# Window attention: order of the first weights, the deal of the next inputs over three steps, and the wait of the scores

### What is the reference?

```python
x = x + _L0_attn_ref(_layernorm(x, axis=-1), Wq, bq, Wk, bk, Wv, bv, Wo, bo)

def _L0_attn_ref(x, Wq, bq, Wk, bk, Wv, bv, Wo, bo):
    # 16 heads of 32, 2 groups of keys and values, windows of 64 rows that start every 32
    q = (xp @ Wq + bq).reshape(B, Lp, H, D).transpose(0, 2, 1, 3)
    k = (xp @ Wk + bk).reshape(B, Lp, G, D).transpose(0, 2, 1, 3)
    v = (xp @ Wv + bv).reshape(B, Lp, G, D).transpose(0, 2, 1, 3)
    ...
    scores = jnp.einsum('brgnqd,bgnkd->brgnqk', qg, kw) * scale
    attn = jax.nn.softmax(scores, axis=-1)
    og = jnp.einsum('brgnqk,bgnkd->brgnqd', attn, vw)
    ...
    return o @ Wo + bo
```

### What does the change do?

The weights of keys and values are loaded ahead of the query weights, into a buffer of their own, and split between the transposes of the first batches. The first K waits for those two alone, and the first Q for the query weights. The output weights are split behind the first step of the first turn; in that turn W goes to the second step. In every turn the transposes of the next inputs (N) move from two in the second step and two in the third to two, one and one in the first three steps. The scores of a turn's first step wait, for each half of the heads, only for the queries of that half.

```diff
@@ -149,13 +149,14 @@
     KQ = [("K", 0)] + [("Q", m) for m in range(KC)]
     HEAD = [[("N", s) for s in range(TB)] + KQ]
     FULL = [
-        [("V", 0), ("O", 0), ("A", 0), ("W", 0), ("W", 1), ("M", 0)],
-        [("O", 1), ("N", 0), ("A", 1), ("M", 1), ("N", 1)],
-        [("O", 2), ("N", 2), ("A", 2), ("M", 2), ("N", 3)],
+        [("V", 0), ("O", 0), ("A", 0), ("W", 0), ("W", 1), ("M", 0), ("N", 0), ("N", 1)],
+        [("O", 1), ("A", 1), ("M", 1), ("N", 2)],
+        [("O", 2), ("A", 2), ("M", 2), ("N", 3)],
         [("O", 3), KQ[0], ("A", 3)] + KQ[1:] + [("M", 3)],
     ]
-    FIRST = [[f for f in fs if not (f[0] == "A" and s < 1 or f[0] == "O" and s < 2 or f[0] == "M" and s < 3)]
+    FIRST = [[f for f in fs if not (f[0] == "A" and s < 1 or f[0] == "O" and s < 2 or f[0] == "M" and s < 3 or f[0] == "W")]
              for s, fs in enumerate(FULL)]
+    FIRST[1] = [("W", 0), ("W", 1)] + FIRST[1]
     LAST = [[f for f in fs if f[0] not in "NKQ"] for fs in FULL]
     TAIL = [[("O", 0), ("A", 0), ("M", 0)], [("O", 1), ("M", 1)], [("M", 2)]]
     fills = Fills(HEAD, FIRST, FULL, LAST, TAIL, TURNS, 4)
@@ -166,6 +167,7 @@
 
         return next((n for n, f in enumerate(fs) if f[0] == "A"), len(fs) - 1)
 
+    KV_BEHIND = [1, 2]
     HALVED = "KQVWANM"
 
     def back(turn, s, n):
@@ -231,8 +233,9 @@
         ps_t = [bank(f"ps_t{u}") for u in range(2)]
         ps_f = [bank(f"ps_f{n}") for n in range(4)]
 
-        w_in = [sem(f"w_in{n}") for n in range(4)]
+        w_in = [sem(f"w_in{n}") for n in range(3)]
         w_hi, w_lo, b_in = sem("w_hi"), sem("w_lo"), sem("b_in")
+        kv_in, kv_hi, kv_lo = sem("kv_in"), sem("kv_hi"), sem("kv_lo")
         ident_done, power_ready, zeroed = sem("ident"), sem("power"), sem("zeroed")
         xa_in = [sem(f"xa_in{s}") for s in range(TB)]
         xr_in = [sem(f"xr_in{s}") for s in range(TB)]
@@ -262,19 +265,16 @@
                                [dst[:, a, n * half:(n + 1) * half, :] for a in (HI, LO)], half))
         kv = 2 * D
         kv_src = [(w.rearrange("(c p) n -> p c n", p=P), (j, e)) for j, w in enumerate((Wk, Wv)) for e in range(2)]
-        N_KV = 2
-
-
-        rooms = [stage[:, 0, :], stage[:, 1, :], h2[:].rearrange("t n c -> t (n c)"),
-                 probs[:].rearrange("t u h k -> t (u h k)")]
+
+        rooms = [stage[:, 0, :], stage[:, 1, :], hs[:].rearrange("p n c t -> p (n c t)")[:, 0:half * C]]
         ROOMS = len(rooms)
-
-        def staged(n, c):
-            return rooms[n % ROOMS].rearrange("p (c n) -> p c n", c=c)
-
-
-        plan = [stages[0], stages[1], "kv", stages[2], stages[3]]
-        KQ_PLAN = 3
+        kv_raw = h2[:].rearrange("p n (c k) -> p n c k", c=KC)
+
+        def staged(n):
+            return rooms[n % ROOMS].rearrange("p (c n) -> p c n", c=half)
+
+        plan = stages
+        Q_PLAN = 2
 
         PARTS = {name: ((name, HI), (name, LO), (f"{name}_raw", 0)) for name in ("wq", "xT", "wk", "wv")}
 
@@ -346,14 +346,11 @@
                 for s in range(TB):
                     load_xa(Turn(0), s, None)
                 def load_w(n, what):
-                    if what == "kv":
-                        for src, (j, e) in kv_src:
-                            at = staged(n, 2 * KC)[:, j * KC:(j + 1) * KC, e * kv:(e + 1) * kv]
-                            sp.dma_start(at, src).then_inc(w_in[n % ROOMS], 16)
-                    else:
-                        sp.dma_start(staged(n, half), what[0][0][0]).then_inc(w_in[n % ROOMS], 16)
-
-                for n, what in enumerate(plan[:ROOMS]):
+                    sp.dma_start(staged(n), what[0][0][0]).then_inc(w_in[n % ROOMS], 16)
+
+                for src, (j, e) in kv_src:
+                    sp.dma_start(kv_raw[:, j, :, e * kv:(e + 1) * kv], src).then_inc(kv_in, 16)
+                for n, what in enumerate(plan[:Q_PLAN]):
                     load_w(n, what)
                 for c in range(KC):
                     sp.dma_start(bqs[:, c:c + 1], bq[c * P:(c + 1) * P].rearrange("(p a) -> p a", a=1)) \
@@ -362,9 +359,9 @@
                     sp.dma_start(bks[e * kv:(e + 1) * kv, :], bk.rearrange("(p a) -> p a", a=1)).then_inc(b_in, 16)
                     sp.dma_start(bvs[e * kv:(e + 1) * kv, :], bv.rearrange("(p a) -> p a", a=1)).then_inc(b_in, 16)
                 sp.dma_start(bos[:], bo.rearrange("(a n) -> a n", a=1).to_broadcast([T, C])).then_inc(b_in, 16)
-                for n, what in enumerate(plan[ROOMS:], ROOMS):
-
-                    sp.wait_ge(w_lo, n - ROOMS + 1)
+                for n, what in enumerate(plan[Q_PLAN:], Q_PLAN):
+                    if n >= ROOMS:
+                        sp.wait_ge(w_lo, n - ROOMS + 1)
                     load_w(n, what)
 
                 def store_x1(turn, s, at, f):
@@ -676,15 +673,17 @@
                 def turn_of(turn):
                     for s, fs in enumerate(fills.lists[fills.which(turn)]):
                         step(turn, s, fs, "TS")
+                        if turn.reg is None and (turn.at, s) == (0, 0):
+                            for n in range(Q_PLAN, len(plan)):
+                                split(n, plan[n])
 
                 def split(n, what):
-                    arrivals = sum(len(kv_src) if plan[m] == "kv" else 1 for m in range(n % ROOMS, n + 1, ROOMS))
-                    act.wait_ge(w_in[n % ROOMS], 16 * arrivals)
-                    if what == "kv":
-                        act.activation(wk[:, HI], staged(n, 2 * KC)[:, 0:KC], ACT.Copy)
-                        act.activation(wv[:, HI], staged(n, 2 * KC)[:, KC:2 * KC], ACT.Copy).then_inc(w_hi, 1)
-                    else:
-                        act.activation(what[1][HI], staged(n, half), ACT.Copy).then_inc(w_hi, 1)
+                    act.wait_ge(w_in[n % ROOMS], 16 * (n // ROOMS + 1))
+                    act.activation(what[1][HI], staged(n), ACT.Copy).then_inc(w_hi, 1)
+
+                def split_kv(j):
+                    act.wait_ge(kv_in, 16 * len(kv_src))
+                    act.activation((wk, wv)[j][:, HI], kv_raw[:, j], ACT.Copy).then_inc(kv_hi, 1)
 
                 def high_early(names):
                     for name in names:
@@ -696,16 +695,16 @@
                 norm1(Turn(0), 1)
                 for n in range(TB):
                     fill(Turn(-1), ("N", n))
+                    if n in KV_BEHIND:
+                        split_kv(KV_BEHIND.index(n))
                     if n + 2 < TB:
                         norm1(Turn(0), n + 2)
-                for n in range(KQ_PLAN):
+                for n in range(Q_PLAN):
                     split(n, plan[n])
                 act.wait_ge(b_in, B_ALL)
                 act.wait_ge(zeroed, 5)
                 for f in KQ:
                     fill(Turn(-1), f)
-                for n in range(KQ_PLAN, len(plan)):
-                    split(n, plan[n])
                 turn_of(Turn(0))
                 with act.Fori(0, loop) as j:
                     turn_of(Turn(1, j))
@@ -727,13 +726,12 @@
 
                 def split(n, what):
                     dve.wait_ge(w_hi, n + 1)
-                    if what == "kv":
-                        dve.tensor_tensor(wk[:, LO], staged(n, 2 * KC)[:, 0:KC], wk[:, HI].bitcast(F32), ALU.subtract)
-                        dve.tensor_tensor(wv[:, LO], staged(n, 2 * KC)[:, KC:2 * KC], wv[:, HI].bitcast(F32),
-                                          ALU.subtract).then_inc(w_lo, 1)
-                    else:
-                        dve.tensor_tensor(what[1][LO], staged(n, half), what[1][HI].bitcast(F32), ALU.subtract) \
-                            .then_inc(w_lo, 1)
+                    dve.tensor_tensor(what[1][LO], staged(n), what[1][HI].bitcast(F32), ALU.subtract).then_inc(w_lo, 1)
+
+                def split_kv(j):
+                    w = (wk, wv)[j]
+                    dve.wait_ge(kv_hi, j + 1)
+                    dve.tensor_tensor(w[:, LO], kv_raw[:, j], w[:, HI].bitcast(F32), ALU.subtract).then_inc(kv_lo, 1)
 
                 def stats(turn, s, xin, st, mv, st_ready, mv_ready):
                     dve.bn_stats(st[:, s % 2, :], xin[:, s, :]).then_inc(st_ready, 1)
@@ -853,14 +854,12 @@
                     stats1(Turn(0), s)
                 for n in range(TB):
                     fill(Turn(-1), ("N", n))
-                for n in range(KQ_PLAN):
+                    if n in KV_BEHIND:
+                        split_kv(KV_BEHIND.index(n))
+                for n in range(Q_PLAN):
                     split(n, plan[n])
                 for f in KQ:
                     fill(Turn(-1), f)
-                for n in range(KQ_PLAN, len(plan)):
-                    split(n, plan[n])
-
-                dve.wait_ge(w_lo, len(plan))
                 turn_of(Turn(0))
                 with dve.Fori(0, loop) as j:
                     turn_of(Turn(1, j))
@@ -939,10 +938,9 @@
                     last.then_inc(fill_ready, 1)
 
                 def scores(turn, s):
-                    if s == 0:
-
```

(7 more changed lines are left out.)

### Where does the old version spend its time?

One profiled execution on the slowest core, in us unless ns is written; L12 is line 12 of the kernel. 1 busy time (PEld: TensorE's weight loads), 2 busy tenths in 40 slices (PEclk: granted clock), 3 DMA queues, 4 the chain that ended last, 5 costly groups with the idle time before them and its releaser, 6 DMA issues. The chain is left out here.

```text
span 2532.5 us, 45792 instructions
## 1 busy us (share of the span) xinstructions
PE 2426.6 (96%) x14893; PEld 2209.0 (87%) x14893; DVE 1681.7 (66%) x4774; ACT 1303.8 (51%) x3307; POOL 1168.7 (46%) x1561
## 2 busy tenths in 40 slices
PE   6999999799999999999999989999999999999898
PEld 5898888689998998999898979999999999999686
DVE  6777877475666657575656666665757575757676
ACT  5777776354544545454545454454545454545511
POOL 4767777243434435343433344443435343535254
PEclk9999999899999999999999999999999999999899
DMA  4454556211211112121122121111112121112343
GB/s 116 158 171 145 174 164 233 94 35 57 60 50 48 58 43 71 38 63 54 39 91 76 54 69 58 43 54 39 58 46 68 37 64 42 55 62 103 125 143 121
DMA packets 101476, 207.69 MB, mean 82 GB/s; under 512 B 20048, under 2 KB 49456, under 8 KB 101152
## 3 DMA queue, kind: packets, MB, share of 16 engines
q1 hardware_dynamic: 95680, 186.78, 23.2%
q0 software_dynamic: 5600, 18.41, 2.2%
HBM read 139.83 MB, written 65.32 MB: 81 GB/s over the span
## 5 line engine op out<-in xcount | busy, mean ns | idle before, releaser
L1400 POOL TENSOR_SCALAR x_probs<-x_probs,x_inv 112x376 f32<-112x376 f32 x512 | 633.4, 1246 | 190.8 <-DVE x_inv L1600 190.8
L1394 POOL TENSOR_SCALAR x_bias<-x_top 112x1 f32<-112x1 f32 x512 | 123.6, 241 | 906.4 <-DVE x_top L1572 906.1
L1456 ACT ACTIVATE x_probs<-x_probs,x_bias 112x376 f32<-112x376 f32 x512 | 308.5, 603 | 420.9 <-POOL x_bias L1394 420.9
L1715 PE MATMUL x_ps_r<-x_wo,x_oT 128*128 128x512 f32 x1344 | 344.8, 392 | 1.4 <-DVE x_wo L1498 1.4
L1701 PE MATMUL x_ps_f<-x_xT,x_wq 128*128 128x448 f32 x1536 | 339.2, 370 | 2.5 <-DVE x_v L1543 1.9
L1661 PEld LDWEIGHTS x_ps_o<-x_pT,x_v 128*128 128x128 f32 (+1 forms) x2304 | 294.4, 191 | 33.9 <-DVE x_pT L1579 15.5
L1661 PE MATMUL x_ps_s<-x_kT,x_qT 128*112 128x376 f32 x1536 | 313.4, 339 | 4.1 <-DVE x_top L1572 4.1
L1661 PE MATMUL x_ps_f<-ctxT,x_wk 128*128 128x376 f32 x1536 | 307.4, 336 | 8.0 <-POOL x_ident L45 5.7
L1661 PE MATMUL x_ps_f<-x_wv,ctxT 128*128 128x512 f32 (+1 forms) x1152 | 304.7, 402 | 4.7 <-DVE x_kT L1543 4.6
L1661 PE MATMUL x_ps_o<-x_pT,x_v 128*128 128x224 f32 (+1 forms) x2304 | 299.1, 274 | 10.6 <-DVE x_pT L1579 10.6
L1701 PEld LDWEIGHTS x_ps_f<-x_xT,x_wq 128*128 128x128 f32 x1536 | 280.6, 188 | 30.4 <-DVE x_v L1543 8.7
(11 more groups left out here) (228 smaller groups left out, 3943.6 us busy)
## 6 DMA issues: line engine op xcount, KB each, us to landing
ctxT<-ctxs SPq DMA_DIRECT2D x62, 752.0 KB, 4.5
ctxs<-ctxT SPq DMA_DIRECT2D x32, 752.0 KB, 5.2
x_xT<-h2T SPq DMA_DIRECT2D x15, 896.0 KB, 4.9
room<-in_ctx_dram SPq DMA_DIRECT2D x32, 256.0 KB
experts<-in_L_ffn_W_dram SPq DMA_DIRECT2D x32, 256.0 KB, 4.4
w_xa<-in_x_dram SPq DMA_DIRECT2D x32, 224.0 KB, 4.8
w_xr<-in_x_dram SPq DMA_DIRECT2D x32, 224.0 KB, 4.4
x<-w_xr SPq DMA_DIRECT2D x32, 224.0 KB, 5.1
```

Source lines behind the costliest of these rows:

```text
L1394: pool.tensor_scalar(bias[:, m:m + 1], top[:, m:m + 1], -0.1 * NEG, -SCALE, ALU.max, ALU.mult) \
L1400: pool.tensor_scalar(probs[0:T, m, 0:SE], probs[0:T, m, 0:SE], inv[:, m:m + 1], None, ALU.mult).then_inc(normed, 1)
L1456: act.activation(probs[0:T, m, 0:SE], probs[0:T, m, 0:SE], ACT.Exp, bias=bias[:, m:m + 1], scale=SCALE, accum_out=total[:, m:m + 1]).then_ ...
L1715: last = pe.matmul(ps_r[:], oT[:, a, h, slot:slot + P], wo[:, b_, h, :], start=h == 0 and (a, b_) == PASSES[0], stop=h == H - 1 and (a, b_ ...
```

### How long did it take before?

| what | before |
| --- | --- |
| time, median of 3 (lowest to highest) | 2533.36 us (2530.43 to 2534.04) |
| profiled execution: time, span | 2534.25 us, 2532.5 us |
| TensorE matmul busy (PE) | 2426.6 us, 96% |
| TensorE weight load busy (PEld) | 2209.0 us, 87% |
| VectorE (DVE), ScalarE (ACT), GpSimd (POOL) busy | 1681.7 us, 1303.8 us, 1168.7 us |
| mean granted TensorE clock | 0.987 |
| 0 to 33 us: PE busy, granted clock | 15.69 us, 1.00 |
| 33 to 47 us: PE busy, granted clock | 8.82 us, 0.80 |
| 192 to 245 us (a steady stretch of 53 us): PE busy, granted clock | 51.12 us, 1.00 |

### What did the forecast say?

It took TensorE to set the pace, waiting inside a step on ScalarE's queue. A stall of 19 us, less 4 for the finer wait, less 5 for the start, gave +10 us: 2543 us, range 2533 to 2553.

### What happened to the run time?

Slower: a run takes 0.91% more time than it did.

| what | before | after |
| --- | --- | --- |
| time, median (lowest to highest) | 2532.54 us (2530.43 to 2534.04) | 2556.51 us (2553.37 to 2557.28) |
| span of the profiled execution | 2532.5 us | 2555.6 us |
| matmul busy (PE), instructions | 2426.6 us, 14893 | 2439.2 us, 14893 |
| mean granted TensorE clock | 0.987 | 0.981 |

The changed kernel is slower: its time is 1.0091 times that of before, with a 95% interval of 1.0076 to 1.0105.

The account below looks back on a forecast made before the run.

Parts of the forecast that it names:

- the stall behind ScalarE's queue: End of first step: TensorE waits for the second batch's normalised input, 3.2 us in each of six loop turns, 19 us.
- the other waits of a turn: Waits of 0.59 and 0.71 us: perhaps half go, about 4 us, taken back by the third batch's wait in step two.
- the finer wait: Ahead of a turn's first scores: removes the 0.57 us wait for the last query in about seven turns, 4 us.
- the start: First keys nearly 3 us earlier, the 1.72 us ahead of the first scores mostly gone; given 5 us.
- the +10 that was forecast: Whole kernel: net slowdown in us, the sum 19 less 4 less 5.
- The rival that it named: First step: ScalarE, relieved in later steps, halves the stall; with the start, 2526 us; chance of faster 0.14.

### Why was the prediction right in its direction and fell short in its size?

It said slower, 2543 us within 2533 to 2553; 2556.51 us was measured.

**The main cause of the outcome.** The next inputs' transposes were dealt into the first step of a turn earlier than ScalarE could write the second input. TensorE stood still for 1.10 us (for a PSUM bank) and for 1.79 us (for that input) in each of the six loop turns, and behind that it ran at half its clock for some 3.5 to 6 us. By turn lengths the waiting cost 19.7 us and the half clock 13.1 us. With the deal put back alone the kernel took 2524.06 us, against 2556.51 with it and 2533.26 for the kernel before; with the new deal alone it took 2567.61.

**Right: the stall behind ScalarE's queue.** The prediction put the cost of the new deal's waiting at 3.2 us a turn: it took the time at which the second input had been written before, added the two evictions that now go ahead of it on ScalarE, and set this against the time at which TensorE gets there. (Its own figures, 204.4 less 200.30 less 0.8, make it 3.3.) With both waits filled with products that nobody reads, so that the clock stays up, a loop turn takes 53.68 us against 50.39 with the old deal: 3.29 us. The fill left the end of the waits where it was, 11.75 us behind the turn's value product, so this part is waiting. The place is right too: the transposed probabilities stand 12.19 us behind the turn's value product (205.26 less 193.07), and were forecast 12.2 us behind it (204.4 less 192.20). The 1.10 us for a bank, which VectorE frees behind ScalarE, the prediction did not name; the stall ends with the input all the same.

**Right: the other waits of a turn.** It expected nothing on balance from the two old waits of 0.59 and 0.71 us inside the steps, as the third batch would meet a similar wait. With the new deal the second and third steps have waits of 0.63 and 0.71 us.

**Too small: the finer wait.** It was given 0.57 us a turn, 4 us in all, by the idle time ahead of the scores. With the old deal and the rest of the change a loop turn took 50.39 us against 51.32: 0.93 us, 5.6 us in six turns. The idle time in brackets was not the whole gap: in the rows before, the scores began 1.50 us after the transposed probabilities (239.11 and 240.61), in those after 0.70 us (249.83 and 250.53). Before, then after:

```profile
239.11 0.93 PE L974 MATMUL w_ps_t<-w_ident,w_probs 112*128 112x112 f32 x8
240.61 0.61 PE L879 MATMUL w_ps_s<-w_kd,w_qa 128*112 128x256 f32 x3 [0.57 <-DVE w_qb L771]
```
```profile
249.83 0.93 PE L972 MATMUL w_ps_t<-w_ident,w_probs 112*128 112x112 f32 x8
250.53 0.58 PE L878 MATMUL w_ps_s<-w_kd,w_qa 128*112 128x256 f32 x3
```

That is 0.80 us of the 0.93. The rest lies mostly in these scores themselves: their groups of three start 0.34 us apart in place of 0.35, about 0.1 us over the eight groups. No run shows why.

**Nearly right: the start.** It was given 5 us. The first value product came 5.3 us earlier, of which 1.2 us were lost again in the first turn; 4.1 us were left at the second turn's value product (85.40 against 89.48). That it came out so near is in part luck, as the runs with this start differ by up to 0.6 us there.

**The step that failed: it priced the stall as waiting alone.** It took for granted that TensorE goes on behind the wait at the speed that the loop turns had before. It did not: the granted clock behind the wait was 0.50, the lower of its two levels, 1.2 GHz, and the same eight transposes took 1.70 us in place of 0.93. The trace of before had shown the like in its first turn: behind waits of 4.10 and 1.08 us these transposes took 1.75 us and three score products 0.84 us, at a granted clock of 0.50 from 45.98 to 51.37.

```profile
42.17 0.66 PE L915 MATMUL w_ps_f<-w_ident,w_vt 64*128 64x64 f32 x4 [4.10 <-issue]
...
45.98 1.75 PE L974 MATMUL w_ps_t<-w_ident,w_probs 112*128 112x112 f32 x8 [1.08 <-ACT sums L615]
...
48.17 0.84 PE L879 MATMUL w_ps_s<-w_kd,w_qb 128*112 128x256 f32 x3
```

With the waits filled by useless products the clock of every loop turn was 1.00, and the turn took 53.68 us against 55.86. That is 2.18 us a turn and 13.1 us in all, which the sum left out. The means of 0.94 and 0.97 of a turn are mixtures of 0.50 in the slow stretch and 1.00 outside it. The Trainium skill's page "TensorE: Matmul & The Clock Gate", section "What's actually happening", lists two states of this clock gate, half and full. The trace agrees, with 0.50 in the slow stretch and 1.00 in undisturbed turns.

The parts, by turn lengths, make the whole:

| part | us |
| --- | --- |
| waiting by the new deal, 6 x (53.68 - 50.39) | +19.7 |
| half clock behind it, 6 x (55.86 - 53.68) | +13.1 |
| finer wait of the scores and the rest of the change in the loop, 6 x (50.39 - 51.32) | -5.6 |
| start and first turn, 85.40 - 89.48 | -4.1 |
| sum | +23.1 |
| spans, 2555.6 - 2532.5 | +23.1 |

Without the second line the sum is +10.0 us, the +10 that was forecast. That it fits so well is luck: the finer wait came to 5.6 us and not 4, the start to 4.1 and not 5, the waiting to 19.7 and not 19, and these errors cancel. The rival that it named, a ScalarE that catches up and halves the stall, did not come about: ScalarE did stand idle 2.11 us earlier in the step, until the context transposes were done, but behind that it had no idle time ahead of the input, and the waits of the first step are alike in each loop turn. Nor does the 2526 us given for it follow from the prediction's terms: with half of the 19 us they give about 2534.

### What carries over to other kernels?

Before work is moved to an earlier place in a busy engine's list, look at when the engine that feeds it will reach that item in its own list. Here the input would have come late even at its old place in ScalarE's list: by the rows of before, where it was finished at 203.04, the estimate is a wait of 2.4 us (the transposed probabilities near 203.5 in place of 201.1). The two evictions that now go ahead of it bring this to the 3.3 us a turn that were measured, though the input's factors were ready 3.2 us earlier. No run moved the input forward in ScalarE's list, so what that would give back is not shown. Where TensorE gets new waits, price the clock behind them too, from a stretch of the same trace that shows the lower level: here it cost 2.18 us a turn on top of the waiting. A change of several parts is worth taking apart: with the old deal the rest of this one made the kernel faster, 2524.06 us against 2533.26.

### What did the runs show of the hardware?

Waits of 1.10 and 1.79 us with only four transposes of 0.60 us between them were followed by a granted clock of 0.50, in every one of the six loop turns, while single waits of 0.57 to 0.82 us between stretches of work, two or three in a turn, left it at 1.00. The slow stretch was not of one length: it ended near 214.70 in one turn, 6.1 us after the wait, and near 156.6 in another, some 3.5 us after it, so turns took 55.30 to 56.55 us. In the turn shown, from 203.83 to 210.74, TensorE did nothing but transposes and the two waits. The filling put other products in the place of the waits, so the runs do not tell whether the waits alone let the clock fall or the waits together with the transposes around them. Filling the waits with products that are thrown away, down to 0.15 and 0.16 us, was enough to keep the clock at 1.00 in all six loop turns, and saved 2.18 us a turn.
